# Cross attention with a mixture of experts on one core: eight reorderings of a software pipeline

## The edit

- K is projected and split ahead of Q, and its DMAs no longer wait for Q's; a first K product goes to a bank of its own.
- The heads in the value products are regrouped (4c + 3r instead of 3c and 12 + c), so that one DVE operation normalises where there were two.
- The bias products of three of the eight transposed score groups in a step, (0,0), (1,0) and (1,1), are taken out: they are formed once at the start, kept in SBUF (`bias_T`) and copied into the PSUM bank, by ScalarE for (0,0) and by DVE for the other two.
- The second norm moves from DVE to ScalarE as one scaled and biased copy; GpSimd makes its bias with two more small operations. `inverse_deviation2(a, 0)` now goes ahead of the weighing, and one pair is weighed there instead of two.
- The low parts of Q and K move from DVE to GpSimd, which reads a copy that ScalarE makes of the projection.
- GpSimd weighs chunk by chunk; `crep` is loaded in two halves with a semaphore each.
- The halving of `wd_sb` moves to ScalarE; the first norm on DVE uses another instruction.
- For the last group the high and low routing weights are stacked in one operand, one product a chunk instead of two.

The core of the diff:

```diff
@@ TensorE @@
-                bank = ps_st[g % 2]
+                bank, n, seeded = ps_st[(g + 1) % 2], 2 * NHG * a + NHG * b + g, (b, g) in ((0, 0), (1, 0), (1, 1))
...
+                if (b, g) == (0, 0):
+                    pe.wait_ge(seed0_sb, a + 1)
+                elif seeded:
+                    pe.wait_ge(seed1_sb, 2 * a + g + 1)
+                elif not (at_start(a) and b == 0 and g < 2):
+                    pe.wait_ge(exp_sb, n - 1)
...
+                first = False if seeded else bias(bank, g)[0]
...
-                        h = 3 * c if r == 0 else 12 + c
+                        h = 4 * c + 3 * r
...
-                    elif c % 2 == 0:
-                        pe.wait_ge(hc_sb, PAIRS * f + c // 2 + 1)
+                    else:
+                        pe.wait_ge(hc_sb, SHARED * f + c + 1)
...
-                    mm(ps_spread[c], select_r[:, c, :], cwT_hi[:], start=True, stop=False, skip_group_check=True)
-                    last = mm(ps_spread[c], select_r[:, c, :], cwT_lo[:], start=False, stop=True, skip_group_check=True)
+                    last = mm(ps_spread[c], select_r[:, c, :], cwT_r[:], start=True, stop=True, skip_group_check=True)
@@ ScalarE @@
+            def qk_copy(p, k):
+                act.wait_ge(qklo_sb, 2 * p)
+                fn(qk_full[:, k, :], ps_qk[:, k * T:(k + 1) * T], ACT.Identity, bias=bqk_sb[:, k:k + 1]).then_inc(qkfull_sb, 1)
...
+            def seed_first(a, p):
+                if p is not None:
+                    act.wait_ge(qkfull_sb, 2 * p)
+                if at_start(a):
+                    act.wait_ge(bias_sb, 2)
+                fn(ps_st[1][:], bias_T[:, 0, :], ACT.Copy).then_inc(seed0_sb, 1)
...
+            def norm2(a, b):
+                act.wait_ge(nmr2_sb, 2 * a + b + 1)
+                act.wait_ge(x1_sb, 2 * a + b + 1)
+                if not at_start(a):
+                    act.wait_ge(x2T_mm, a)
+                fn(x2n[:, b, :], x1_all[:, a * NB + b, :], ACT.Identity, bias=nmr2[:, b:b + 1],
+                   scale=rstd2[:, b:b + 1]).then_inc(x2n_sb, 1)
...
+                act.wait_ge(s_wd, 16)
+                fn(wd_sb[:], wd_sb[:], ACT.Copy, scale=0.5).then_inc(wd_half, 1)
@@ VectorE @@
+            def seed(a, g):
+
+                dve.wait_ge(exp_sb, 2 * NHG * a + NHG + g - 1)
+                v.tensor_copy(ps_st[(g + 1) % 2][:], bias_T[:, g, :]).then_inc(seed1_sb, 1)
...
-            def norm2(a, b):
-                dve.wait_ge(rstd2_sb, 2 * a + b + 1)
-                dve.wait_ge(mv2_sb, 2 * a + b + 1)
-                if not at_start(a):
-                    dve.wait_ge(x2T_mm, a)
-                v.tensor_scalar(x2n[:, b, :], x1_all[:, a * NB + b, :], mv2[:, b, 0:1], rstd2[:, b:b + 1],
-                                ALU.subtract, ALU.mult).then_inc(x2n_sb, 1)
@@ GpSimd @@
                 g.tensor_tensor(ve2[:, b:b + 1], mv2[:, b, 1:2], eps_sb[:, b:b + 1], ALU.add).then_inc(ve2_sb, 1)
+                g.tensor_tensor(minus[:, b:b + 1], zero[:], mv2[:, b, 0:1], ALU.subtract).then_inc(minus_sb, 1)
...
+                g.tensor_tensor(nmr2[:, b:b + 1], minus[:, b:b + 1], rstd2[:, b:b + 1], ALU.mult).then_inc(nmr2_sb, 1)
...
             def weigh_experts(f, pair, buf):
-                if pair == 0:
-                    pool.wait_ge(s_crep, 32 * f + 32)
+                if pair in (0, PAIRS // 2):
+                    pool.wait_ge(s_crep[2 * pair // PAIRS], 32 * f + 32)
                 pool.wait_ge(hid_sb, NCH * f + 2 * pair + 2)
-                h2, c2 = hid[:, buf, 2 * pair:2 * pair + 2, :], crep[:, 2 * pair:2 * pair + 2, :]
-                g.tensor_tensor(h2, h2, c2, ALU.mult).then_inc(hc_sb, 1)
+                for c in (2 * pair, 2 * pair + 1):
+                    g.tensor_tensor(hid[:, buf, c, :], hid[:, buf, c, :], crep[:, c, :], ALU.mult).then_inc(hc_sb, 1)
...
-                    for pair in range(2, PAIRS):
+                    for pair in range(1, PAIRS):
                         weigh_experts(f - 1, pair, abuf)
                 if a is not None:
                     add_bo(a)
                 if p is not None:
                     copy_ctx(p)
+                    qk_low(p, 1)
+                    qk_low(p, 0)
                 if q is not None:
                     inverse_deviation1(q)
                 if a is not None:
+                    inverse_deviation2(a, 0)
                     if f is not None:
                         weigh_experts(f, 0, 1 - abuf)
-                        weigh_experts(f, 1, 1 - abuf)
-                    inverse_deviation2(a, 0)
                     inverse_deviation2(a, 1)
...
-            pool.wait_ge(rstd2_sb, 2)
-            pool.wait_ge(s_wd, 16)
-            g.tensor_scalar(wd_sb[:], wd_sb[:], 0.5, None, ALU.mult).then_inc(pool_setup, 1)
```

More of the change, by code:

```diff
@@ L209, in stacks @@
-                sp.dma_start(qk_dram[buf, 4], qk_parts[:, 1, 0, :]).then_inc(s_qkd, 16)
-                sp.wait_ge(s_qkd, 32 * p + 32)
+                sp.dma_start(qk_dram[buf, 0:2].rearrange("n d t -> d n t"), qk_parts[:, 0]).then_inc(s_qd, 16)
+                if at_start(p):
+                    sp.wait_ge(act_pads, 1)
+                elif isinstance(p, int) and p == 1:
+                    sp.wait_ge(dve_pads, 2)
+                sp.wait_ge(s_kd, 32 * p + 32)
+                for plane, row in ((2, 0), (3, 2 * DH)):
+                    src = bass.AP(qk_dram.tensor, (buf * 5 + plane) * (P * T), [[H * T, 2 * DH], [1, H * T]])
+                    sp.dma_start(stacks_sb[row:row + 2 * DH, buf, 1].rearrange("r h t -> r (h t)"), src).then_inc(s_stack, 16)
@@ L211, in stacks @@
                 if at_start(p):
                     sp.wait_ge(dve_pads, 1)
[L213 to L218, removed]
+                sp.wait_ge(s_qd, 16 * p + 16)
@@ L240, in load_rest @@
                 sp.dma_start(x_all[:, 4 * NB:, :], x[:, 4 * NB:, :]).then_inc(s_x_rest, 16)
-                sp.dma_start(select[:], c_select).then_inc(s_select, 16)
+                sp.wait_ge(dve_pads, 3)
+                for row in (0, 32):
+                    sp.dma_start(select[row:row + E], c_select).then_inc(s_select, 16)
             def step(f, a, p, q, abuf):
@@ L361, in scores_T @@
                         pe.wait_ge(act_pads, 2)
[L362 to L376, removed]
+                first = False if seeded else bias(bank, g)[0]
+                for h in range(HG * g, HG * g + HG):
+                    o = (h - HG * g) * P
                     last = mm(bank[:, o:o + P], ks[buf][:, h, b * P:(b + 1) * P], qs[buf][:, h, b * P:(b + 1) * P],
@@ L406, in attention_T @@
             def attention_T(a, b, f):
+                if at_start(a) and b == 0:
+                    pe.wait_ge(bias_sb, 2)
                 pe.wait_ge(attn_sb, 2 * a + b + 1)
@@ L438, in weights_T, with weights_T_twice @@
                 last.then_inc(cwT_mm, 1)
+            def weights_T_twice(f):
+                pe.wait_ge(cw_sb, f + 1)
+                for row in (0, 32):
+                    for b in range(NB):
+                        last = mm(ps_pv[row:row + E, b * P:(b + 1) * P], cw[:, b, :], ident[:], start=True, stop=True,
+                                  skip_group_check=True)
+                last.then_inc(cwT_mm, 1)
             def up(f, c):
@@ L481, in down, with first @@
                     last.then_inc(dn_mm, 1)
+            def first():
+                scores(0, 0, 0, 0)
+                scores(0, 0, 1, 0)
+                keep_clock(1)
+                project_q(1)
+                project_k(1)
+                scores(0, 0, 2, 0)
+                keep_clock(3)
+                scores(0, 0, 3, 0)
+                keep_clock(2)
+                scores(0, 1, 0, 0)
+                keep_clock(2)
+                shift_T(0, 0)
+                scores(0, 1, 1, 0)
+                keep_clock(3)
+                scores(0, 1, 2, 0)
+                keep_clock(3)
+                scores(0, 1, 3, 0)
+                keep_clock(9)
+                shift_T(0, 1)
+                keep_clock(2)
+                scores_T(0, 0, 0, 0)
+                scores_T(0, 0, 1, 0)
+                scores_T(0, 0, 2, 0)
+                scores_T(0, 0, 3, 0)
+                scores_T(0, 1, 0, 0)
+                weigh_values(0, 0)
+                scores_T(0, 1, 1, 0)
+                values_T(0, 0)
+                scores_T(0, 1, 2, 0)
+                scores_T(0, 1, 3, 0)
+                attention_T(0, 0, None)
+                weigh_values(0, 1)
+                project_out(0, 0)
+                project_v(1)
+                values_T(0, 1)
+                attention_T(0, 1, None)
+                project_x(2)
+                project_out(0, 1)
             def step(f, a, p, q, abuf):
-                fs, as_, ps, qs_ = f is not None, a is not None, p is not None, q is not None
                 def late_down(*chunks):
[L488 to L492, removed]
+                    if not at_start(f): down(f - 1, chunks, abuf, f)
+                scores(a, 0, 0, abuf)
```

(173 more changed lines are left out.)

420 lines of the change are left out of this document (172 added, 248 removed).

## The program it belongs to

```python
h   = layernorm(x)                                   # no scale, no shift
Q,K,V = h @ Wq.T + bq, ctx @ Wk.T + bk, ctx @ Wv.T + bv   # 16 heads of 8
S   = Q @ K.T / sqrt(8) + m[head] * softplus(1000 + |i - j|)
x1  = x + softmax(S) @ V @ Wo.T + bo
z   = layernorm(x1)
p   = softmax(z @ Wr); keep the two largest of 16 -> c[token, expert]
y   = x1 + sum_e c[:, e] * (silu(z @ Wg[e]) * (z @ Wu[e])) @ Wd[e] \
         + (silu(z @ Sg) * (z @ Su)) @ Sd            # experts 64 wide, shared 128
```

## The kernel as it stood

| | before |
|---|---|
| median of three runs | 274.15 us |
| the profiled execution | 272.32 us, span 270.5 us |
| PE, matmul busy | 228.4 us, 84% |
| DVE busy | 167.6 us, 62% |
| ACT busy | 114.0 us, 42% |
| GpSimd (POOL) busy | 68.8 us, 25% |
| start, to the first expert product | about 51 us |
| a middle step | 28.0 to 28.4 us |
| from the last group's norm to the end | about 25 us |
| GpSimd halving `wd_sb`, once | 3.13 us, from 47.04 us |

### Its profile

How to read it: one execution, slowest core, us unless ns; L and a number is a source line. 1 busy time by engine, 2 the same in 40 slices (tenths; PEclk the granted TensorE clock), 3 DMA queues, 4 the chain that set the end, 5 groups by cost and what they waited for, 6 DMA issues and landing times.

```text
span 270.5 us, 5960 instructions
## 1 busy us (share of the span) xinstructions
PE 228.4 (84%) x1959; PEld 185.4 (69%) x1959; DVE 167.6 (62%) x641; ACT 114.0 (42%) x259; POOL 68.8 (25%) x120
## 2 busy tenths in 40 slices
PE   3807867597979997999699979998899879987995
PEld 3705645475768775977498758866797678766885
DVE  4405716894579556965497459835793479343782
ACT  7494362136523652365225622563137313651320
POOL 3300003601361117210641055004600460027000
PEclk9977799799999999999999999999799979997999
DMA  4352545045403460147015700651054400160000
GB/s 145 114 106 87 130 117 218 0 104 97 87 2 93 58 159 1 57 78 178 0 50 79 159 18 9 120 144 33 0 119 92 101 1 4 33 149 0 0 22 19
DMA packets 11798, 20.17 MB, mean 75 GB/s; under 512 B 2432, under 2 KB 9072, under 8 KB 10368
## 3 DMA queue, kind: packets, MB, share of 16 engines
q1 hardware_dynamic: 10576, 18.45, 29.2%
q10 hardware_dynamic: 1200, 1.43, 1.8%
HBM read 15.97 MB, written 3.78 MB: 73 GB/s over the span
## 4 chain that ended last, share of the span: by engine, by line
PE 41%; DMA 21%; issue 12%; DVE 10%; POOL 8%; ACT 4%; SPq 2%; ACTq 0%; DVEq 0%; POOLq 0%
DMA crep<-cw_dram 14%; PE ps_m L479 11%; PE ps_up L453 8%; POOL hid L1159 6%; PE ps_s L334 4%; PE ps_up L458 3%; DMA cw_dram<-cwT 3%; DVE nmax L835 3%; PE ps_st L367 2%; PE ps_up L277 2%; POOL rstd L1131 2%; DMA stacks_sb<-qk_dram 2%; PE ps_st L429 2%; PE ps_st L377 2%; DVE x2n L887 1%
## 5 line engine op out<-in xcount | busy, mean ns | idle before, releaser
L1159 POOL TENSOR_TENSOR hid<-hid,crep 128x512 f32<-128x512 f32 x28 | 35.0, 1270 | 85.6 <-DMA crep<-cw_dram 81.5
L479 PE MATMUL ps_m<-wd_sb,hid 128*128 128x128 f32 x288 | 48.1, 298 | 7.9 <-DVE x_all L868 7.9
L941 DVE SCALAR_TENSOR_TENSOR tg<-th,ps_up 128x256 f32<-128x256 f32 x72 | 30.0, 417 | 35.7 <-ACT th L677 35.4
L632 ACT ACTIVATE probs<-ps_st 128x512 f32<-128x512 f32 x64 | 38.0, 597 | 28.5 <-PE ps_st L377 23.6
L835 DVE TENSOR_REDUCE nmax<-ps_s 128x4 f32<-128x512 f32 x64 | 42.8, 682 | 10.5 <-PE ps_s L334 10.0
L677 ACT ACTIVATE th<-ps_up 128x256 f32<-128x256 f32 x72 | 27.6, 384 | 46.1 <-PE ps_up L458 46.1
L479 PEld LDWEIGHTS ps_m<-wd_sb,hid 128*128 128x128 f32 x288 | 39.9, 204 | 10.4 <-issue 5.4
L334 PE MATMUL ps_s<-stacks_sb 96*128 96x128 f16 x256 | 25.3, 231 | 6.6 <-DVE nmax L835 6.6
L947 DVE TENSOR_TENSOR hid<-tg,ps_up 128x256 f32<-128x256 f32 x72 | 29.8, 414 | 0.8
L334 PEld LDWEIGHTS ps_s<-stacks_sb 96*128 96x128 f16 x256 | 18.4, 104 | 13.3 <-DVE nmax L835 9.9
L453 PE MATMUL ps_up<-x_hi,wg_hi 128*128 128x256 f32 x72 | 27.1, 376 | 0.3
(11 more groups left out here) (126 smaller groups left out, 434.1 us busy)
## 6 DMA issues: line engine op xcount, KB each, us to landing
crep<-cw_dram SPq DMA_DIRECT2D x14, 512.0 KB, 5.5
stacks_sb<-qk_dram SPq DMA_DIRECT2D x32, 128.0 KB, 3.8
qk_dram<-qk_parts SPq DMA_DIRECT2D x8, 256.0 KB, 2.3
out_y<-x_all SPq DMA_DIRECT2D x8, 128.0 KB, 5.8
wg_sb<-in_wgT ACTq DMA_DIRECT2D x1, 576.0 KB, 3.3
wu_sb<-in_wuT ACTq DMA_DIRECT2D x1, 576.0 KB, 3.4
wd_sb<-in_wd SPq DMA_DIRECT2D x1, 576.0 KB, 6.1
x_all<-in_x SPq DMA_DIRECT2D x2, 256.0 KB, 3.7
```

Of the source, the lines that this page charges most:

```text
L479: last = mm(ps_dn[:, b * P:(b + 1) * P], hid[:, buf, c, b * P:(b + 1) * P], wd_sb[:, c, :], start=(c == 0 and b == 0), stop=(c == SHARED), ...
L632: fn(probs[:, b, g * HG * P:(g + 1) * HG * P], ps_st[g % 2][:], ACT.Exp).then_inc(exp_sb, 1)
L941: v.scalar_tensor_tensor(out=tg[:, c % 2, :], in0=th[:, c % 2, :], scalar=1.0, in1=ps_up[c % 2][:, 0, :], op0=ALU.add, op1=ALU.mult).then_ ...
L1159: g.tensor_tensor(h2, h2, c2, ALU.mult).then_inc(hc_sb, 1)
```

## Expected

TensorE was taken to bound the middle steps, with most idle at the turn; 274.15 us less 15 for seven steps (about 2.2 each), 2.5 for the start's norm and 1 for K first and stacking gave about 256 us, between 249 and 263.

## Measured

The edit saved 9.4% of the run time.

The changed kernel takes 247.99 us (median of four runs, 246.86 to 249.56) against 274.29 us before: a ratio of 0.9057, 95% interval 0.8989 to 0.9125. The profiled executions are the longest of the changed kernel's four runs (249.56 us, span 247.8 us) and a short one of the kernel before (272.32 us, span 270.5 us), so the traces differ by 22.7 us, less than the medians do. Runs over 1.5 per cent above the shortest of their kernel are left out of these ratios, and where an experiment had such runs, the others are given one by one.

The account below looks back on a forecast made before the run.

Parts of the forecast that it names:

- bias products: TensorE in the middle steps: taking out three groups' products saves about 1.25 us of its time a step.
- turn of the step: Late weighing on GpSimd delays DVE, residual and TensorE; untying it removes 1.2 us of idle a step, up to 2.
- charge of 0.5 us a step: Added DVE and ScalarE copies and GpSimd's low parts hold up some score groups, costing 0.5 us a step.
- the norm beside the halving of the down weights: At the start, the 3.26 us norm beside GpSimd's halving, with TensorE waiting 3.23 us, goes, for 2.5 us.
- K ahead of Q: Projecting K first gives, together with the stacked spread, perhaps 1.5 us, partly lost to extra DVE setup.
- stacked spread: Stacked routing weights in the last group give, together with K first, perhaps 1.5 us, partly lost to DVE setup.
- way to the other side: Seeded groups' serial chain and loaded GpSimd cost 3 us in each of seven steps against 2.2 gained: about 276 us.

## Afterwards

### Why the prediction was right in direction and wrong in size

The prediction was 256 us, with a range from 249 to 263 us; 247.99 us was measured, one us below the range, a gain of 26.3 us by the medians where 18 was forecast. The direction was right. The traces of before and after hold 22.7 us of the gain. The other 3.6 us lie between the profiled executions and their medians (272.32 against 274.29 us before, 249.56 against 247.99 us after), and no trace says in which part.

Two more kernels divide the 22.7 us: the changed kernel with all three parts of the turn put back (GpSimd's order, the norm on DVE, the load in one piece) and all biases formed on TensorE (span 264.5 us), and that kernel with the new turn (248.8 us). The four traces come from three chips.

| part | forecast | traces |
|---|---|---|
| turn of the step, seven times | about 10 us | 15.7 us |
| work of the bias products, seven steps | 8.8 us | 8.0 us |
| what the ready biases hold up | part of -3.5 us | -4.6 us |
| the rest of the change, in the steps | part of -3.5 us | -1.9 us |
| start | 3.5 us, with the last group | 5.2 us |
| last group | in the start's | 0.3 us |

- **Main cause: the turn of the step.** At the end of each step GpSimd weighs hidden values by routing weights that land late, and the inverse deviation of the second norm, the norm on DVE, the residual and TensorE's down products stood in a row behind it. With GpSimd's old order, the norm on DVE and the load of the weights in one piece all put back, in a kernel that also forms all its biases on TensorE, the time was 266.29 to 269.90 us (ratio to the kernel before 0.9715, 0.9446 to 0.9983); the same kernel with the new turn took 250.65 us (0.9064, 0.8999 to 0.9129, an interval clear of the other). In the traces seven steps shrink from 200.1 to 184.4 us, 2.2 us a step: 15.7 of 22.7 us.
- **The step that failed** was to price the turn by its idle time alone, read from one middle step at full clock: 1.2 us a step for certain, up to 2, and about 1.45 in the sum. The idle time was about right: 20.0 us in seven steps became 11.1, 1.3 us a step. But the same products also kept TensorE busy for less time, 173.3 in place of 180.1 us, and 5.5 of these 6.8 us lie in the three tied steps in which the granted clock was 0.50, for 13.6 us together; with the new turn it was full in all seven. The prediction had no term for the clock. The kernel before shows it too: the step from 190.57 us had its clock at 0.50 for 4.7 us and took 29.30 us, the one ahead of it, at full clock, 27.85. In the two profiled executions of the changed kernel no step shows it.
- **The bias products** were taken to save 1.25 us of TensorE's time a step. They save 8.0 us of work in seven, as forecast, but put back alone they cost only 3.4 us in the steps of the traces and about 3 us by the medians (250.65 against 247.70 us), as more than half of them fills time in which PE otherwise waits. With the old turn no cost shows at all (266.29 to 269.90 us with them, 267.01 and 270.88 us without), though that spread could hide 3 us. In the kernel before, leaving out the low slope products (0.75 us a step) gave a ratio of 0.988, while the wait for the residual grew from 7.9 to 10.5 us. Counting busy time in the two traces of before and after misleads here: a middle step has 1.45 us less work and only 0.6 us less idle, but the kernels between them show that most of the gain came from the turn.
- **The charge of 0.5 us a step** for added copies, 3.5 us in all, was too low. With the ready biases PE is idle for 4.6 us more in seven steps: 2.7 us more for ScalarE's copy of the value products, 1.7 us more for the DMA of the shift rows and 0.4 us for seeded banks. At the start the seeded banks cost another 2.3 us of waiting. The seven steps with the turn undone and no ready biases take 1.9 us more than in the kernel before, so the rest of the change gains nothing there. A turn priced too low and products priced too high, net of their copies, nearly cancelled; that the steps came out at 17.2 us where 15 were forecast is in part luck.
- **The start** was given 2.5 us for the norm beside the halving of the down weights, and 1 us net for K ahead of Q and the last group. It gave 5.2 us in the trace and 7.0 us in a second profiled execution of the changed kernel. The norm's part was right: the wait behind it fell from 3.23 to 0.74 us. The term for K ahead was too small: the first scores came at 17.35 and not 20.78 us, 3.4 us earlier, though K ahead was not tried alone. Between, ten microseconds at half clock (a granted 0.50 from 30 to 40 us) gave some back; with the biases on TensorE the start ended at 42.67 and not 45.06 us.
- **The stacked spread** of the last group gave next to nothing: from the last transpose to the end 22.0 us before, 21.7 after.
- **The way to the other side**, that GpSimd with more work becomes the wait of each step, did not come to be as a slowdown. But GpSimd's new order costs about 5 us beside the old one (247.70 against 242.82 us), once the load in halves and the norm on ScalarE are there.

The norm of 3.26 us on DVE lay over GpSimd's halving of 3.13 us, which is recorded as beginning 0.05 us later. In the changed kernel with the norm put back on DVE and the halving left on ScalarE, that first norm took 0.35 us:

```profile
42.11 0.35 DVE L1020 TENSOR_SCALAR x2n<-x_all,mv,rstd 128x128 f32<-128x128 f32 x1
```

The Trainium skill, page "SBUF — State Buffer", section "SBUF: two separate sides", says that VectorE, in some of its operations, and GpSimd share a pair of ports as an exclusive lock, held by whichever starts first for its whole instruction. The long norm beside the halving agrees with it; that DVE's is recorded as the first to start and yet is the one that is stretched does not follow from it, and the recorded starts lie only 0.05 us apart.

What isn't settled: three parts of the change act on the same turn. GpSimd's new order alone (261.77 us, ratio 0.944) and the load in halves alone (254.20 and 257.00 us, 0.9241) each bring over half of the whole gain in the kernel before. The norm's move was not tried alone there; beside the halves and the old order it is worth about 5 us (247.08 to 248.64 us without it, ratio 0.9029; 242.82 us with it, 0.8768, on another chip). Their gains don't add up. Nor is it settled why the clock falls after one idle turn and not after another. Why the new order costs 5 us beside the others is shown only in part: PE's wait for the DMA of the shift rows is 6.7 us with it (5.0 in a second profiled execution) and 2.6 us without. After the turn GpSimd then weighs six chunks (4.16 us) and not four (2.79 us) before it makes the low parts of Q and K, which begin 5.55 us after the step's first transpose and not 4.27. That the stack loads behind them then crowd out the small DMA was not tried.

### What to carry to other kernels

Look at the handover between steps before counting the work of the busiest engine, and price it by the clock behind it as well as by its idle time: with a tied handover, taking 0.75 us a step from TensorE gained 1.2 per cent (0.4 to 2.0), and one small calculation moved ahead of a late wait on GpSimd gained 5.6 per cent. When a change has several cures for the same wait, undoing one shows nothing or the wrong sign; undo all of them together, and try each alone in the kernel before. Then drop those that the others have made needless: here the old order with the two other cures ran in 242.8 us, faster than the whole change.

### What the runs showed that was not expected

- The clock of TensorE is part of the price of a wait. With all biases on TensorE the mean granted clock over the span was 0.968 with the old turn and 0.993 with the new one; it was 0.955 in the kernel before and 0.979 in the changed one.
- The start ran longer at half clock in the kernels with less work for TensorE. In the changed kernel the clock was 0.50 from 29.9 to 40.2 us, and the start ended at 45.06 us; in a second profiled execution it was 0.50 from 27.7 to 34.5 us, and the start ended at 43.28 us. In the two kernels that form all biases on TensorE it was 0.50 for 3.4 us (29.5 to 32.9 and 30.8 to 34.2 us), and the start ended at 42.67 and 42.70 us. Whether the missing products or the waits for the copies lower the clock was not tried.
- Two halves of a load with a semaphore each moved the first use from 8.7 us (117.63 to 126.34) to 6.6 us (108.65 to 115.28) after the weights' DMA was issued, with the same bytes on the same queue, in two kernels that differ in nothing else. Over all seven steps it was 8.5 to 9.5 us with one piece and 6.2 to 7.8 us with two; in two of the seven the halves had landed before the hidden values were ready.
